# First stage: scales of all rows computed ahead, norms on ScalarE, convolved rows in two buffers; linear layers: bias added by VectorE

### What does this kernel compute?

```python
# first layer, beginning: x is layernorm(x) here
xn = x * rsqrt(mean(x * x, -1) + 1e-6) * norm1_w
xc = silu(causal_depthwise_conv(xn, conv_w) + conv_b)   # 4 taps along the 512 positions
q, k = l2norm(heads(xc @ wq)), l2norm(heads(xc @ wk))   # 16 heads of 16
v = heads(xc @ wv)
beta, alpha = sigmoid(xc @ wb), sigmoid(xc @ wa + 4.0)
...
# first linear layer
out = einsum('bsk,nk->bsn', x, CB) * (SCB * (1.0 / 127.0)) + bias
# second linear layer
y = real(ifft(einsum('bnd,do->bno', fft(x, axis=-1), w), axis=-1)) + bias
```

### Which lines change?

In the first stage VectorE computes, in three parts (row 0; rows 1 and 2; rows 3 to 7), for every tile of the part one scale that unites both norms, and the shift -mean x scale. ScalarE normalises with them. xc has two buffers. ScalarE's silu of the next row stands before the last tile of a row; the lengths are computed one row later on VectorE. The loops are unrolled. In the linear layers the product with one partition is dropped; the bias is loaded to all partitions and VectorE adds it to py in PSUM ahead of the statistics.

```diff
+    PARTS = (1, 3, BATCH)
-        xc = sb("xc", [P, KC, SEQ])
+        xc = sb("xc", [P, 2, KC, SEQ])
-        x_scale = sb("x_scale", [P, 2, TPB])
+        x_scale = sb("x_scale", [P, 6, NT])
...
-            def row(b, last=False, more=True):
+            def row(b):
                 pe.wait_ge(xc_ready, b + 1)
...
                     done.then_inc(tile_ready, 1)
-                    if j == 1 and not last:
+                    if j == 0 and b + 1 < BATCH:
                         turn_input(b + 1)
...
         @block.scalar
         def _(act):
-            act.wait_ge(loaded, 16 * 4)
-            act.wait_ge(consts, 2)
+            def normalise(b):
+                part = [n for n, end in enumerate(PARTS) if b < end][0]
+                act.wait_ge(scales_ready, part + 1)
+                wait_from(act, turned, b)
+                for j in range(TPB):
+                    t = TPB * b + j
+                    last = act.activation(xn[:, j, :], core.X[:, t, :], ACT.Identity, bias=x_scale[:, 5, t:t + 1], scale=x_scale[:, 0, t:t + 1])
+                last.then_inc(xn_ready, 1)
...
-            def row(b, last=False, more=True):
-                wait_from(act, tile_ready, TPB * b)
+            def bend(b):
+                wait_from(act, tile_ready, TPB * (b - 1))
                 for k in range(KC):
                     act.wait_ge(conv_ready, KC * b + k + 1)
-                    done = act.activation(xc[:, k, :], conv[:, k, :], ACT.Silu)
+                    done = act.activation(xc[:, b % 2, k, :], conv[:, k, :], ACT.Silu)
                 done.then_inc(xc_ready, 1)
...
+            normalise(0)
+            act.wait_ge(loaded, 16 * 4)
+            act.wait_ge(consts, 2)
+            copy_input(0)
+            normalise(1)
+            bend(0)
+            for b in range(BATCH):
                 for j in range(TPB):
...
-                    if j == 1 and not last:
+                    if j == TPB - 1 and b + 1 < BATCH:
+                        bend(b + 1)
+                    take(b, j)
+                    if j == 0 and b + 1 < BATCH:
                         copy_input(b + 1)
+                    if j == 1 and b + 2 < BATCH:
+                        normalise(b + 2)
...
-            def front_rms(b):
...
+            def scales(first, end):
+                own = slice(TPB * first, TPB * end)
+                for t in range(own.start, own.stop):
+                    chain.mark(dve.bn_stats(core.row_stats[:, t, :], core.X[:, t, :]))
+                chain.wait()
+                for t in range(own.start, own.stop):
+                    chain.mark(dve.bn_aggr(core.row_mv[:, t, :], core.row_stats[:, t, :]))
+                chain.wait()
+                y, v, half, scratch, y2, shift = (x_scale[:, i, own] for i in range(6))
+                mean, var = core.row_mv[:, own, 0], core.row_mv[:, own, 1]
+                chain.mark(dve.tensor_scalar(v, var, LN_EPS, None, ALU.add))
+                rsqrt(dve, chain, y, v, half, scratch)
+                chain.link(dve.tensor_tensor(v, y, y, ALU.mult))
+                chain.link(dve.tensor_tensor(v, v, var, ALU.mult))
+                chain.link(dve.tensor_scalar(v, v, 1e-6, None, ALU.add))
+                rsqrt(dve, chain, y2, v, half, scratch)
+                chain.link(dve.tensor_tensor(y, y, y2, ALU.mult))
+                dve.scalar_tensor_tensor(out=shift, in0=mean, scalar=-1.0, in1=y, op0=ALU.mult, op1=ALU.mult).then_inc(scales_ready, 1)
...
             dve.wait_ge(core.first_loaded, 16)
-            front_rms(0)
+            scales(0, PARTS[0])
+            dve.wait_ge(core.x_loaded, 16)
+            scales(PARTS[0], PARTS[1])
             dve.wait_ge(loaded, 16 * 4)
             convolve(0)
-            dve.wait_ge(turned, 1)
-            dve.wait_ge(core.x_loaded, 16)
-            front_rms(1)
+            scales(PARTS[1], PARTS[2])
             chain.restart()
-            rows_but_two(dve, row)
+            for b in range(BATCH):
+                if b + 1 < BATCH:
+                    convolve(b + 1)
+                if b > 0:
+                    lengths(b - 1)
+                chain.restart()
+            lengths(BATCH - 1)
...
-            sp.dma_start(bias[:, :], row_of(bias_dram)).then_inc(loaded, 16)
+            sp.dma_start(bias[:, :], row_of(bias_dram).broadcast_to([P, DIM])).then_inc(loaded, 16)
...
                     for k in range(KC):
-                        pe.matmul(py[:, b % 2, j, :], xT[:, b % 2, k, j * P:(j + 1) * P], w[:, k, :], start=k == 0, stop=False)
-                    last = pe.matmul(py[:, b % 2, j, :], ones[:, :], bias[:, :], start=False, stop=True)
+                        last = pe.matmul(py[:, b % 2, j, :], xT[:, b % 2, k, j * P:(j + 1) * P], w[:, k, :], start=k == 0, stop=k == KC - 1)
                 last.then_inc(y_ready, 1)
...
+                chain.link(dve.tensor_tensor(py[:, b % 2, :, :], py[:, b % 2, :, :], bias[:, :].unsqueeze(1).broadcast_to([P, TPB, DIM]), ALU.add))
                 row_stats_of(b + 2, [py[:, b % 2, j, :] for j in range(TPB)] + (tiles_of(b + AHEAD) if b + AHEAD < BATCH else []))
```

More of the change, by code:

```diff
@@ L258, in delta_project @@
         pq = ps("pq", [P, 2, 2, SEQ])
-        loaded, consts = sem("loaded"), sem("consts")
+        loaded, consts, scales_ready = sem("loaded"), sem("consts"), sem("scales_ready")
         xn_ready, turned, xs_ready, conv_ready, xc_ready = (sem(n) for n in ("xn_ready", "turned", "xs_ready", "conv_ready", "xc_ready"))
@@ L285, in row @@
                         for k in range(KC):
-                            done = pe.matmul(pq[:, j % 2, half, 0:hi - lo], xc[:, k, j * P:(j + 1) * P], w[:, k, lo:hi],
+                            done = pe.matmul(pq[:, j % 2, half, 0:hi - lo], xc[:, b % 2, k, j * P:(j + 1) * P], w[:, k, lo:hi],
                                              start=k == 0, stop=k == KC - 1)
                     done.then_inc(tile_ready, 1)
-                    if j == 1 and not last:
+                    if j == 0 and b + 1 < BATCH:
                         turn_input(b + 1)
@@ L293, in _ @@
             pe.wait_ge(loaded, 16 * 4)
-            rows_but_two(pe, row)
+            for b in range(BATCH):
+                row(b)
         @block.scalar
         def _(act):
-            act.wait_ge(loaded, 16 * 4)
-            act.wait_ge(consts, 2)
+            def normalise(b):
[6 more added lines that the diff above has]
+                last.then_inc(xn_ready, 1)
             def copy_input(b):
@@ L306, in copy_input @@
                 last.then_inc(xs_ready, 1)
-            def row(b, last=False, more=True):
-                wait_from(act, tile_ready, TPB * b)
+            def bend(b):
+                wait_from(act, tile_ready, TPB * (b - 1))
                 for k in range(KC):
                     act.wait_ge(conv_ready, KC * b + k + 1)
-                    done = act.activation(xc[:, k, :], conv[:, k, :], ACT.Silu)
+                    done = act.activation(xc[:, b % 2, k, :], conv[:, k, :], ACT.Silu)
                 done.then_inc(xc_ready, 1)
-                for j in range(TPB):
[L315 to L324, removed]
-                    if j == 1 and not last:
@@ new lines, in take @@
+            def take(b, j):
+                act.wait_ge(tile_ready, TPB * b + j + 1)
+                heads = slice(HEADS * b, HEADS * (b + 1))
+                for c in range(3):
+                    src = pq[:, j % 2, c // 2, c % 2 * DIM:c % 2 * DIM + DIM].rearrange("p (h e) -> p e h", e=HD)
+                    act.activation(qkv[:, j, c * HD:(c + 1) * HD, heads], src, ACT.Copy).then_inc(qk_ready if c == 1 else tile_read, 1)
+                for c in range(2):
+                    at = DIM + c * HEADS
+                    done = act.activation(gates[:, j, c, heads], pq[:, j % 2, 1, at:at + HEADS], ACT.Sigmoid,
+                                          bias=gate_bias[:, c:c + 1])
+                done.then_inc(tile_read, 1)
@@ L326, in row @@
+            normalise(0)
[5 more added lines that the diff above has]
+            for b in range(BATCH):
+                for j in range(TPB):
+                    if j == TPB - 1 and b + 1 < BATCH:
+                        bend(b + 1)
+                    take(b, j)
+                    if j == 0 and b + 1 < BATCH:
                         copy_input(b + 1)
-            copy_input(0)
-            rows_but_two(act, row)
+                    if j == 1 and b + 2 < BATCH:
+                        normalise(b + 2)
@@ L339, in row @@
                 wait_from(pool, qk_done, b)
-                own = qkv[:, :, 0:2 * HD, bass.ds(HEADS * b, HEADS)]
+                own = qkv[:, :, 0:2 * HD, HEADS * b:HEADS * (b + 1)]
                 pool.tensor_tensor(sq[:, :, :, :], own, own, ALU.mult).then_inc(sq_ready, 1)
-            row(0)
-            with pool.Fori(1, BATCH) as b:
+            for b in range(BATCH):
                 row(b)
@@ L389, in lengths @@
                 for c in range(2):
```

(11 more changed lines are left out.)

### What did one profiled run look like?

One profiled execution on the slowest core, in us unless ns is written; L12 is line 12 of the kernel. 1 busy time (PEld: TensorE's weight loads), 2 busy tenths in 40 slices (PEclk: granted clock), 3 DMA queues, 4 the chain that ended last, 5 costly groups with the idle time before them and its releaser, 6 DMA issues. The chain is left out here.

```text
span 6318.4 us, 67988 instructions
## 1 busy us (share of the span) xinstructions
PE 4405.5 (70%) x19653; PEld 2305.4 (36%) x19852; DVE 4502.8 (71%) x10079; ACT 2937.1 (46%) x5784; POOL 2911.4 (46%) x2104
## 2 busy tenths in 40 slices
PE   4400000798867889888889986399388887688887
PEld 2200000455532333333333332266143433344444
DVE  6699999454166999999999997512676665355554
ACT  3222222113426666666666662344144444387783
POOL 1289898102236888788788875112311110200001
PEclk7655555898878999999999999599598988699997
DMA  1200000001532444444444444323322221243431
GB/s 32 80 0 0 1 0 0 16 0 53 153 101 97 142 139 145 139 149 142 150 143 147 148 142 136 104 80 89 95 71 70 73 65 30 42 75 65 74 51 34
DMA packets 287925, 517.22 MB, mean 82 GB/s; under 512 B 36785, under 2 KB 196978, under 8 KB 287314
## 3 DMA queue, kind: packets, MB, share of 16 engines
q1 hardware_dynamic: 262226, 466.80, 25.4%
q0 software_dynamic: 12288, 33.57, 1.7%
q10 hardware_dynamic: 13056, 12.59, 0.6%
HBM read 428.56 MB, written 84.28 MB: 81 GB/s over the span
## 5 line engine op out<-in xcount | busy, mean ns | idle before, releaser
L1873 POOL TENSOR_TENSOR scans_G<-scans_G,scans_Cs 128x1024 f32<-128x1024 f32 x512 | 1223.3, 2393 | 361.4 <-DVE scans_G L1949 358.1
L1949 DVE TENSOR_TENSOR_SCAN scans_G<-scans_dA,scans_B 128x1024 f32<-128x1024 f32 x512 | 1169.3, 2284 | 57.5 <-ACT scans_dA L1723 5.6
L1571 PE MATMUL scans_py<-scans_G,ident 128*128 128x512 f32 x2048 | 987.7, 605 | 7.5 <-POOL scans_G L1873 4.8
L1723 ACT ACTIVATE scans_dA<-scans_delta,scans_A 128x511 f32<-128x511 f32 x1024 | 669.3, 717 | 254.7 <-DVE scans_G L1949 253.2
L1941 DVE TENSOR_TENSOR scans_B<-scans_B,scans_du 128x1024 f32<-128x1024 f32 x512 | 617.7, 1207 | 4.0 <-PE scans_B L1559 2.3
L1571 PEld LDWEIGHTS scans_py<-scans_G,ident 128*128 128x128 f32 x2048 | 391.3, 193 | 369.9 <-issue 284.2
L1559 PE MATMUL scans_B<-scans_parts,scans_pick 128*128 128x512 bf16 x940 | 292.2, 386 | 228.8 <-DVE scans_G L1949 223.1
L3297 DVE CUSTOM_DVE_ANT_0 causal_prob<-causal_far,causal_pscore 128x384 f32<-128x384 f32 (+3 forms) x512 | 243.5, 485 | 279.1 <-PE causal_pscore L3060 270.2
L480 PE MATMUL scan_pk<-ident,qkv 64*128 64x64 f32 x384 | 51.9, 317 | 542.9 <-ACT scan_kqv L508 509.9
L525 ACT ACTIVATE scan_seen<-scan_states 128x1024 f32<-128x1024 f32 x128 | 131.0, 1024 | 617.6 <-DVE scan_states L637 470.9
L2822 ACT ACTIVATE lsh_prob<-lsh_pscore,lsh_top 128x512 f32<-128x512 f32 x256 | 175.7, 686 | 449.5 <-DVE lsh_top L2901 448.6
(11 more groups left out here) (502 smaller groups left out, 10361.7 us busy)
## 6 DMA issues: line engine op xcount, KB each, us to landing
scans_Cs<-c_rows SPq DMA_DIRECT2D x512, 512.0 KB, 3.7
lsh_stack<-lsh_query_parts SPq DMA_DIRECT2D x256, 128.0 KB, 3.1
causal_stack<-qk_parts SPq DMA_DIRECT2D x256, 128.0 KB, 6.7
lsh_others<-lsh_angles SPq DMA_DIRECT2D x64, 256.0 KB, 4.3
sorted_x<-scan_blank SPq DMA_DIRECT2D x2, 6144.0 KB, 28.9
moe_xs<-sorted_x SPq DMA_DIRECT2D x48, 256.0 KB, 3.2
moe_sorted_y<-moe_ys ACTq DMA_DIRECT2D x48, 256.0 KB, 3.7
qk_parts<-causal_parts SPq DMA_DIRECT2D x24, 512.0 KB, 4.5
```

The costliest lines, as they stand in the source:

```text
L1571: done = pe.matmul(py[:, c % 2, :], core.ident[:, :], G[:, s % REUSE, i, :], start=False, stop=q == NQ - 1 and i == Q - 1)
L1723: done = act.activation(dA[:, s % RING, i, 1:], delta[:, p, c, 1:], ACT.Exp, scale=A[:, side(b), c, Q * q + i:Q * q + i + 1])
L1873: pool.tensor_tensor(G[:, s % REUSE, :, :], G[:, s % REUSE, :, :], Cs[:, s % RING, :, :], ALU.mult).then_inc(hc_ready, 1)
L1949: dve.tensor_tensor_scan(flat(G[:, s % REUSE, :, :]), flat(dA[:, s % RING, :, :]), flat(B[:, s % 2, :, :]), 0.0, ALU.mult, ALU.add).then_i ...
```

### How fast was the old version?

| what | before |
| --- | --- |
| time, median of 3 runs | 6318.42 us (6309.97 to 6319.09) |
| profiled execution, its own time | 6320.28 us |
| span of its trace | 6318.4 us |
| busy in the span: TensorE, VectorE, ScalarE, GpSimd | 4405.5, 4502.8, 2937.1, 2911.4 us |
| last product of the first stage begins | 251.0 us |
| VectorE busy from 256 to 266 us, other engines | 9.28 us, none |
| products of the first linear layer begin | 5366.2 to 5449.9 us |
| products of the second, within it | 6216.2 to 6304.4 us |

### What did the forecast say?

The prediction left VectorE about 15.5 us of convolution and lengths a first-stage row, and took 16.5. Six steps saving 92 us, about 10 lost at the start, some 5 gained at the tail: -87; linear layers -3; forecast 6231 us, range 6220 to 6252.

### Faster or slower?

New time over old: 0.9829, so faster.

The kernel takes 6206.56 us (median of 4 runs, 6202.33 to 6217.09) against 6316.88 us before: 0.9829 of the time, 95% interval 0.9814 to 0.9844. The profiled span fell by 118.1 us, from 6318.4 to 6200.3 us; the executions that were traced took 6320.28 and 6202.33 us, so the two traces lie some 8 us further apart than the medians (110.3 us). The forecast was 6231 us, with 6220 as the low end of its range: the direction held, the gain came out larger.

What follows compares the result with a forecast made beforehand.

Steps and rivals of the forecast that it cites:

- The row of the first stage: First stage: VectorE keeps about 15.5 us a row, row taken as 16.5 us instead of 31.84; six steps save 92 us.
- The start: First stage's beginning: statistics of two rows precede the first convolution, five the second, putting the second back about 10 us.
- The tail: First stage's end: lengths of only one row remain behind the last squares, gaining some 5 us.
- The linear layers: Each linear layer: four 0.48 us bias products leave each row, a 1.18 us add enters; net about -1.5 us, -3 in all.
- the loop through two buffers: Linear layers: loop holding both bias products and add, as VectorE waited 45.9 us for the product; net about -1.5 us a layer.

### Why the prediction missed the size

The kernel went from 6316.88 to 6206.56 us; the prediction said 6231. The main cause of the measured outcome is the first stage, which ended 73.5 us earlier (267.1 to 193.6 us), in the main because statistics and inverse roots left VectorE's row: with the scales computed row by row again, and all else of the new kernel kept, the stage ended 46.6 us later. With only the lengths put back into their own row it ended 14.3 us later; the two need not add up, and how the rest divides was not shown. The second cause, and the one that the forecast missed, is the two linear layers, 39.4 us, through the time that TensorE spent at its low clock.

- **The row of the first stage.** The prediction left VectorE with some 15.5 us a row, took 16.5 in place of 31.84, and so came to 92 us in the six steps from the second row's convolution to the last. Measured: those steps took 228.65 - 36.18 = 192.5 us before and 146.44 - 44.51 = 101.9 us after, a gain of 90.5. The mechanism held, the closeness of the number is partly luck: the first step has no lengths in it yet and took 13.0 us, the second 15.1, near the 15.5, and the four later ones about 18.4, because GpSimd's squares and the convolution's first operation fell together (3.82 us in place of 0.54).
- **The start.** It was to give back 10 us, with the second convolution so much later. It came at 44.51 us against 36.18: 8.3 us, near the forecast.
- **The tail.** It was to gain some 5 us, as only one row's lengths would lie behind the last squares. It lost 8.7 us (47.2 against 38.5 us from the last convolution's start). The step overlooked two things. Deferring the lengths puts three rows' lengths of about 10 us behind the last convolution, where two stood before. It also defers the release of the squares' single buffer, so that the last squares wait for the lengths of the row before. With two buffers for the squares the tail took 41.6 us, so some 5.5 of the 8.7 us hang on the buffer. 90.5 - 8.3 - 8.7 gives the 73.5 us.
- **The linear layers.** This is the step that failed: "net about -1.5 us a layer, -3 in all". It weighed bias products against VectorE's add as if TensorE's speed stayed. It also counted four products of 0.48 us a row, where the trace lists 64 instructions in eight rows, eight a row. The add was priced well (1.23 us against 1.18). What was missed is that TensorE, not the loop through two buffers, was the limit in a large part of each layer: in the first, it was busy without a gap from 5386 to 5430 us at a granted clock of 0.50, with a row taking 14.2 us (transposes at 5397.07 and 5411.28) where one at the high level took 8.4. Three such rows cost about 17 us more (an estimate from these rows), and the layer won 17.2.
- **What kept the clock low.** The one-row bias product was the reason that the clock stayed low so long: with the same number of bias products, but spread over 128 rows, the layers fell from 90.8 and 99.9 to 76.4 and 78.6 us and the stretches at 0.50 that followed a pause from 13 to 44 us to 3 to 7; with the one-row products put back into the new kernel, the layers rose from 73.6 and 77.7 to 98.4 and 108.4 us and the long stretches were back. It did not bring the clock down: before each fall TensorE had paused, in the kernels with and without it, and the same stream of one-row products ran at 1.00 from 5430 to 5451. Whether the single row itself or the wait of 0.33 us at each weight load beside it keeps the clock low stays open.
- **The rest of the linear layers.** Against full-row products, the move to VectorE alone is worth 3.7 us in the traces, but the medians of those two kernels (6300.55 and 6283.88 us) lie 17 us apart, so whether the forecast's -3 would have held without the clock is not settled.

The terms of the prediction add up to -90 us, which is 6228 us and not 6231; the slip is small beside the 36 us that the linear layers were off. The misses of the first stage and of the linear layers also went opposite ways, so the total came out nearer than its parts.

The sign was there to be seen before: the bias product of the first linear layer took 374/478/791 ns (min/median/max), one shape at two clock levels, and at least half of the 64 lay well above the shortest. So was the limit: VectorE waited 45.9 us for the products of that layer, and 14.3 us in the new kernel.

The Trainium skill, "TensorE: Matmul & The Clock Gate", section "What's actually happening", has the clock follow how busy TensorE has been recently. By that alone, with busy as the profile counts it, the stretch without a gap would have run at the high level; this case's trace disagrees, with 0.50 in three windows of 11.00 us busy of 11.00.

The remaining 5.2 us between the two traces lie outside the first stage and the linear layers. All of it and a little more shows between the recurrence of the first layer and the next layer's first gather (1120 to 1578 us before, 458 us; 452 after, at a clock of 0.90 against 0.88); its cause was not followed up, and it may be no more than the difference between two executions.

### What carries over to other kernels?

A matmul that uses one row of the array, such as a bias by a vector of ones, can cost far more than its own duration: look at the granted clock of the stretch and the spread of min, median and max of one shape before pricing it, and compare with the same product over all rows (here 14.4 and 21.3 us less in two layers). When work is deferred past another engine's work, follow the buffer that it releases: here the squares moved to where they collided, and the last ones waited for the deferred lengths. And a second buffer only helps where the engines don't meet again somewhere else: for the squares it gained 5.2 us at the end of the stage and nothing in the rows.

### What did the runs show of the hardware?

- TensorE stayed at 0.50 (1.2 GHz) for three windows of 11 us in which it was busy throughout, while every third pair of its products used one row; it reached 0.84 to 0.96 with as many products over 128 rows. After a pause of TensorE the low level lasted 12 to 45 us with the one-row products and 3 to 10 us without them, although the same one-row stream also ran at 1.00 from 5430 to 5451. A weight load of one row took 184 ns in the median, the full one 190, but at each change between them the load waited 0.33 us at the high level. The Trainium skill, "TensorE: Matmul & The Clock Gate", section "LDWEIGHTS (loading the stationary operand)", says that a load's time goes by the columns and not by the rows; the 184 and 190 ns agree.
- VectorE's tensor-scalar on 128x512 took 3.82 us instead of 0.54 while GpSimd's tensor-tensor of 3.60 to 3.77 us ran, and one on 128x128 took 2.60 instead of 0.23; each ended within 0.3 us of the end of GpSimd's. The Trainium skill, "GPSIMD Engine Reference", section "1. Specifications", says that GpSimd shares its SBUF interfaces with VectorE and contends with some of its instructions, those in a two-port mode among them; these durations show a contention of that kind, but in which mode the two instructions ran no run here shows. The tensor-reduce that overlapped the squares' first 1.05 us (154.60 to 155.65) took 3.61 us, as elsewhere.
